# Two blocks of the gate product side by side at the start of the last stage

## The chip, the cores and the metric

The kernel runs on one Trainium2 chip, on eight cores that don't talk to each other. Each core has a TensorE (PE, matrix products into PSUM), a VectorE (DVE), a ScalarE (ACT), a GpSimd (POOL) and a SyncE (SP), which here only issues DMA. Each engine works through its own instructions in order; they meet in semaphores. PSUM has 8 banks of 128 x 512 float32. The metric is device time in microseconds (us), that of the slowest core, as a median of runs.

## What is computed

The input is x of shape (4, 64, 64, 1024): batch, channel, row f, token. Two layers follow each other, each on a group norm of its input.

```python
x = x + conv_attention(gn(x))     # heads mixed from 64 channels, 8 heads, 1024 tokens, out-projection w_out
u = gn(x)
gate = sigmoid(u @ W.T + b)       # W is 1024 x 1024, over the last axis
gated = u * gate
x = x + where(abs(gated) < threshold, 0, gated)
```

A core takes one batch and half of its rows f: an output of 1024 x 2048 (the last axis by row and channel), held transposed, tokens on the partitions. The large product of the second layer is U (1024 x 2048) by W (1024 x 1024). For precision each float32 factor is split into two float16 parts, head (rounded value) and rest (difference), so that one product becomes three: head by head, head by rest, rest by head.

## The kernel before

The program of each core has a statistics stage, the attention of eight heads (up to about 312 us in the profile), and the gate stage, which the change touches in its first part.

The own output o, 1024 tokens by 256 rows of the four column chunks, is first turned by 16 transposes on TensorE (L793) into banks 0 and 1 (b = 0) and 2 and 3 (b = 1). For each chunk cc of 0 to 3 ScalarE copies its head (L984, into `oS`, in wqkH) and VectorE subtracts it for its rest (`own_rest`, L1340). For chunks 1 to 3 six DMA copies each (L501, SP queue) stack these parts into `oN`, after the semaphore `os_lo` of that chunk.

`outproj(cc, k)` is the out-projection of chunk cc for token tile k (128 tokens): two products of 128 x 512 for cc = 0 (L815), two of 96 x 256 for the others (L810), in one of three banks, `4 + n % 3` with n = 8 cc + k. VectorE adds its result to the input, x1 (L1351), in place in `xT`. While this starts, the second norm's sums are mixed (L821, into bank 7), and a chain of short VectorE instructions makes its scale and shift (`finish_norm`), with a root on ScalarE (L986).

ScalarE then makes U (`normalise`, L994), per chunk and token tile. For chunk 0 the heads of odd token tiles are made by ScalarE as well (L998) and their rests by GpSimd (L1083); even tiles have head and rest on VectorE (L1365, L1375). For the later chunks VectorE makes each head, GpSimd each rest.

The gate product runs in 33 pieces n of a chunk cc by a block e of 128 outputs: n = 8 cc + e, the last one cut in two. A unit is eight token tiles of three products (L842), 24 in all, into bank n % 4. Only the first unit of a chunk (e = 0) waits, token tile by token tile, for the rests of U. In the middle of unit n, behind token tile 3, stands `outproj(cc + 1, e)`:

```python
for k in range(TB):
    if k == TB // 2 and cc + 1 < NCH:
        outproj(cc + 1, e)
    if e == 0:
        wait_u_rest(pe, cc, k)
    for l, (wp, gp) in enumerate(((WH, GH), (WH, GL), (WL, GH))):
```

Behind a unit come, in a loop over n that VectorE, ScalarE and GpSimd each have in their own order:

- VectorE: x1 of the next chunk's token tile e (L1351), its head (L1365), the product of U and gate (L1389), the threshold (L1391).
- ScalarE: U of the next chunk's token tile e (L994), the sigmoid of the unit (L1012), the absolute value (L1017).
- GpSimd: the rest of the next chunk's token tile e (L1083), the sum with x1 (L1095), which SP then stores.

`idle_products` (L553) are products whose result nobody reads.

Of the kernel before, what the change touches and what calls it, by code (L numbers as in the profile page):

```python
# [15 lines left out]
ACT = mybir.ActivationFunctionType  # L16
# [3 lines left out]
P = 128  # L20
# [32 lines left out]
ENGINES = 5  # L53
YBUFS = 4
UNITS = NCH * TB
PIECES = UNITS + 1
# [59 lines left out]
def build(nc, x, x_own, weights, setup_weights, w_qk, W, C, out):  # L116
    ctx = ExitStack()
    with ctx:
# [248 lines left out]
        def wait_rest(eng, h, j):  # L367
            if j in POOL_J:
                eng.wait_ge(lo_pool, h * len(POOL_J) + POOL_J.index(j) + 1)
            else:  # L370
                eng.wait_ge(lo_done, h * len(DVE_J) + DVE_J.index(j) + 1)

        def wait_u_rest(eng, cc, k):
# [141 lines left out]
        def _(pe):  # L515
# [275 lines left out]
            for b in range(CB // 2):  # L791
                for k in range(TB):
                    mm = pe.transpose(bank(2 * b + k // 4)[:, (k % 4) * P:(k % 4 + 1) * P],  # L793
                                      xrT[:, k, b * P:(b + 1) * P], ident)
                mm.then_inc(own_rdy, 1)

            def outproj(cc, k):

                n = cc * TB + k
                if k == 0 and cc == 0:  # L800
                    pe.wait_ge(os_lo, 1)
                elif k == 0:
                    pe.wait_ge(on_ld[cc - 1], 6 * 16)
                if n >= 3:
                    pe.wait_ge(x1_done, n - 2)
                if cc:
                    if n == TB:
                        pe.wait_ge(kn_rdy, 3)
                    for r in range(2):
                        mm = pe.matmul(bank(4 + n % 3)[:, r * CH // 2:(r + 1) * CH // 2], oN[2 * (cc - 1) + r][:, k * P:(k + 1) * P],  # L810
                                       KN[:, :, :].rearrange("p f c -> p (f c)"), start=True, stop=True)
                    mm.then_inc(op_rdy, 1)
                    return
                for l, part in enumerate((KH, KL)):
                    mm = pe.matmul(bank(4 + n % 3), oS[:, cc, k * P:(k + 1) * P], part[:, :, :].rearrange("p f c -> p (f c)"),  # L815
                                   start=l == 0, stop=l == 1)
# [4 lines left out]
            pe.matmul(bank(7)[:, 0:2 * TB], gavg, mom[:, :, :].rearrange("p a k -> p (a k)"),  # L821
                      start=True, stop=True).then_inc(gm_rdy, 1)

            for k in range(TB):
                outproj(0, k)


            for n in range(PIECES):
                cc, e, a, z = piece(n)
                s = cc % 2  # L830
                if n >= 4:
                    pe.wait_ge(gate_rdy, n - 3)
                elif n % 2 == 0:

                    pe.wait_ge(os_lo, n + 2)
# [11 lines left out]
        def _(act):  # L847
# [132 lines left out]
            load_table(ACT.Sqrt)  # L980
            for cc in range(NCH):
                rows = slice(64 * (cc % 2), 64 * (cc % 2) + 64)
                act.wait_ge(own_rdy, cc // 2 + 1)
                nc.scalar.activation(oS[rows, cc, :], pair(2 * (cc // 2))[rows, :], ACT.Copy).then_inc(os_hi, 1)  # L984
            act.wait_ge(var_rdy, 2)
# [17 lines left out]
            for k in range(TB):  # L1003
                normalise(0, k)
            for n in range(PIECES):
                cc, e, a, z = piece(n)
# [92 lines left out]
        def _(dve):  # L1099
# [236 lines left out]
            def own_rest(cc):  # L1336

                rows, rest = ((slice(64 * r, 64 * r + 64)) for r in (cc % 2, 1 - cc % 2))
                dve.wait_ge(os_hi, cc + 1)
                nc.vector.tensor_tensor(oS[rest, cc, :], pair(2 * (cc // 2))[rows, :], oS[rows, cc, :],  # L1340
                                        ALU.subtract).then_inc(os_lo, 1)
# [3 lines left out]
            def x1(cc, k):  # L1345
                n = cc * TB + k
                cols = xT[:, k, cc * CH:(cc + 1) * CH]
                if n == 0:
                    dve.wait_ge(xo_ld, 16 * TB)
                dve.wait_ge(op_rdy, n + 1)  # L1350
                nc.vector.scalar_tensor_tensor(out=cols, in0=bank(4 + n % 3), scalar=1.0 / WO_UP, in1=cols,  # L1351
                                               op0=ALU.mult, op1=ALU.add).then_inc(x1_done, 1)

            dve.wait_ge(gm_rdy, 2)
            step(nc.vector.scalar_tensor_tensor(out=gm[:, :, :], in0=bank(7)[:, 0:2 * TB].rearrange("p (a k) -> p a k", a=2),
                                                scalar=1.0 / TOK, in1=first[:, :, :], op0=ALU.mult, op1=ALU.add))
# [21 lines left out]
            for cc in range(2, NCH):  # L1378
                own_rest(cc)
# [77 lines left out]
```

## Time and profile before

| | us |
|---|---|
| median of 3 runs | 506.69 (505.61 to 508.3) |
| the profiled execution | 506.46 |
| its span, slowest core (core 0) | 504.7 |
| spans of the other seven cores | 501.7 to 503.5 |
| TensorE busy | 464.1 |
| VectorE busy | 356.9 |
| ScalarE busy | 309.5 |
| GpSimd busy | 160.8 |

Times in the rows below are counted from the span's start on core 0. Matrix products are pipelined: the difference between two starts is what one costs, and it is shorter than the duration that its row shows. A row in which several instructions are merged (x2, x24) shows the start of the first. The granted clock is a share of TensorE's 2.4 GHz.

### The profile page before, as it was taken

What the parts mean: (1) busy time and instruction counts of PE and PEld (TensorE: products, weight loads), DVE (VectorE), ACT (ScalarE), POOL (GpSimd) and SP (SyncE); (2) the same over time, 40 slices, a digit from 0 to 9 for tenths busy, and PEclk for the clock granted to TensorE, in tenths of its full rate; (3) what the DMA queues carried; (4) which work ended last, traced back from release to release, by engine and by line L of the source; (5) the groups of instructions that cost most, each with busy time, mean ns of one, the idle gap of its engine ahead of it and who ended that gap; (6) DMA issues with size and microseconds to landing.
All of it is one profiled execution on the core that took longest, in us unless ns stands there. A gap on an engine that the chain in (4) does not pass through costs nothing.

```text
span 504.7 us, 9849 instructions; the slowest of 8 cores (501.7 to 504.7 us)
## 1 busy us (share of the span) xinstructions
PE 464.1 (92%) x4004; PEld 255.4 (51%) x4004; DVE 356.9 (71%) x534; ACT 309.5 (61%) x451; POOL 160.8 (32%) x128
## 2 busy tenths in 40 slices
PE   0799879889999999999999998699999999999995
PEld 0333346445666656565656676144444444444444
DVE  1688677999898989898989379986666544443233
ACT  3469846878888888887879756934343433433222
POOL 0000043515151515151515112135454444443222
PEclk9889979999999999999999999799999999999999
DMA  8999926000606050504030720112111111111111
GB/s 222 345 321 322 323 72 118 3 7 2 170 2 169 4 170 2 157 18 87 1 79 3 245 91 1 31 46 80 43 49 57 42 63 43 42 63 42 63 43 64
DMA packets 22845, 46.76 MB, mean 93 GB/s; under 512 B 8768, under 2 KB 11328, under 8 KB 21776
## 3 DMA queue, kind: packets, MB, share of 16 engines
q1 hardware_dynamic: 22800, 46.13, 30.4%
q8 instruction: 32, 0.52, 0.4%
q14 instruction: 13, 0.11, 0.1%
HBM read 34.93 MB, written 8.42 MB: 86 GB/s over the span
## 4 chain that ended last, share of the span: by engine, by line
PE 67%; DVE 20%; ACT 7%; issue 3%; DMA 2%; SPq 0%; DVEq 0%; ACTq 0%
PE ps L842 32%; PE ps L616 7%; DVE area L1254 6%; PE ps L566 4%; ACT area L963 3%; PE ps L645 3%; DVE mxp L1237 3%; PE ps L571 3%; PE ps L712 2%; PE ps L553 2%; DMA xT<-x 2%; ACT area L955 2%; PE ps L689 2%; PE ps L720 2%; PE ps L688 2%
## 5 line engine op out<-in xcount | busy, mean ns | idle before, releaser
L842 PE MATMUL ps<-area,WH 128*128 128x512 f16 (+1 forms) x528 | 153.6, 374 | 0.5 <-DVE area L1375 0.5
L842 PE MATMUL ps<-area,WL 128*128 128x512 f16 (+1 forms) x264 | 98.6, 373 | 0.0
L1038 POOL TENSOR_TENSOR area<-area 128x1024 f16<-128x1024 f32 x24 | 51.7, 2154 | 135.4 <-ACT area L963 135.4
L1237 DVE TENSOR_REDUCE mxp<-ps 128x1 f32<-128x512 f32 x128 | 79.7, 679 | 2.8 <-PE ps L649 2.2
L842 PEld LDWEIGHTS ps<-area,WH 128*128 128x128 f16 x528 | 51.7, 98 | 55.6 <-issue 1.1
L963 ACT ACTIVATE area<-area 128x1024 f16<-128x1024 f32 x64 | 67.6, 1057 | 17.5 <-PE ps L720 16.1
L955 ACT ACTIVATE area<-ps 128x512 f32<-128x512 f32 x128 | 69.0, 587 | 10.0 <-PE ps L693 4.6
L1254 DVE TENSOR_TENSOR area<-area 128x1024 f16<-128x1024 f32 x40 | 57.7, 1441 | 14.8 <-ACT area L963 13.6
L1095 POOL TENSOR_TENSOR yT<-xrT,xT 128x512 f32<-128x512 f32 (+1 forms) x32 | 40.0, 1251 | 80.8 <-DVE xrT L1391 80.8
L1389 DVE TENSOR_TENSOR xrT<-area,yT 128x512 f32<-128x512 f32 (+1 forms) x33 | 34.3, 1038 | 39.6 <-ACT yT L1012 38.3
L645 PE MATMUL ps<-area 112*128 112x512 f16 x128 | 48.0, 381 | 2.3 <-DVE mxp L1237 1.2
L994 ACT ACTIVATE area<-xT,nmr,rstd 128x512 f32<-128x512 f32 x32 | 25.7, 811 | 39.1 <-DVE xT L1351 39.1
L688 PE MATMUL ps<-area 112*128 112x512 f16 x128 | 49.2, 385 | 0.1
L689 PE MATMUL ps<-area 128*128 128x512 f16 x128 | 49.3, 385 | 0.0
L1083 POOL TENSOR_TENSOR area<-area 128x512 f16<-128x512 f32 x28 | 32.3, 1155 | 40.7 <-ACT area L998 20.4
L712 PE MATMUL ps<-area 128*128 128x65 f16 x512 | 41.1, 192 | 2.9 <-DVE xrT L1265 2.8
L1012 ACT ACTIVATE yT<-ps,small_weights 128x512 f32<-128x512 f32 (+1 forms) x33 | 22.1, 669 | 35.2 <-PE ps L842 35.0
L1017 ACT ACTIVATE xrT<-xrT 128x512 f32<-128x512 f32 (+1 forms) x33 | 20.3, 617 | 36.4 <-DVE xrT L1389 36.4
L714 PE MATMUL ps<-area 128*128 128x66 f16 x512 | 41.1, 194 | 0.0
L842 PEld LDWEIGHTS ps<-area,WL 128*128 128x128 f16 x264 | 25.9, 98 | 29.8 <-issue 0.6
L712 PEld LDWEIGHTS ps<-area 128*128 128x128 f16 x512 | 35.5, 98 | 9.9 <-issue 5.9
L1391 DVE SCALAR_TENSOR_TENSOR xrT<-xrT,small_weights 128x512 f32<-128x512 f32 (+1 forms) x33 | 24.3, 736 | 22.6 <-ACT xrT L1017 22.6
(170 smaller groups left out, 770.7 us busy)
## 6 DMA issues: line engine op xcount, KB each, us to landing
xT<-x SPq DMA_DIRECT2D x16, 1024.0 KB, 15.9
xT<-x_own SPq DMA_DIRECT2D x8, 1024.0 KB, 7.9
out<-yT SPq DMA_DIRECT2D x31, 256.0 KB, 2.4
xT<-W SPq DMA_DIRECT2D x8, 512.0 KB, 5.4
WL<-w_qk SPq DMA_DIRECT2D x1, 1792.0 KB, 22.9
area<-bias_vectors SPq DMA_DIRECT2D x16, 96.0 KB, 3.9
area<-area SPq DMA_DIRECT2D x24, 64.0 KB, 2.4
area<-bias_vectors SPq DMA_DIRECT2D x16, 48.0 KB, 6.1
```

Source lines behind the costliest of these rows:

```text
L645: mm = pe.matmul(MB, QA[s][0:KROWS, i * P:(i + 1) * P], KA[s][0:KROWS, half * CH:(half + 1) * CH], start=True, stop=True)
L688: pe.matmul(o, KA[s][0:KROWS, j * P:(j + 1) * P], QA[s][0:KROWS, cols], start=True, stop=False)
L689: mm = pe.matmul(o, KB[s][:, j * P:(j + 1) * P], QB[s][:, cols], start=False, stop=True)
L712: pe.matmul(otile(i, 0, NF + 1), Phi[j % 2][:, cols], V[s][:, j, 0:NF + 1], start=(j == 0 and i % 4 == 0), stop=False, skip_group_check=True)
L714: pe.matmul(otile(i, 0, OW), Phi[j % 2][:, cols], V[s][:, j, VHI:VW], start=False, stop=False, skip_group_check=True)
L842: mm = pe.matmul(bank(n % 4)[:, 0:z - a], wp[:, k, e * P:(e + 1) * P], gp[s][:, k, a:z], start=(k == 0 and l == 0), stop=(k == TB - 1 and ...
L955: nc.scalar.activation(P32[j % 2][:, half * CH:(half + 1) * CH], turn_bank(2 * j + half), ACT.Exp, scale=SCALE).then_inc(e_done, 1)
L963: nc.scalar.activation(Phi[j % 2], P32[j % 2], ACT.Copy).then_inc(hi_done, 1)
L1038: nc.gpsimd.tensor_tensor(Plo[j % 2], P32[j % 2], Phi[j % 2], ALU.subtract).then_inc(lo_pool, 1)
L1095: nc.gpsimd.tensor_tensor(Y[n % YBUFS][:, 0:z - a], gated[n % 2][:, 0:z - a], xT[:, e, cc * CH + a:cc * CH + z], ALU.add).then_inc(y_rdy, 1)
L1237: nc.vector.tensor_reduce(mxp[:, i, half:half + 1], MB, AX.X, ALU.max).then_inc(m_free, 1)
L1254: nc.vector.tensor_tensor(Plo[j % 2], P32[j % 2], Phi[j % 2], ALU.subtract).then_inc(lo_done, 1)
```

## The change

Four things are changed, all in the way into the gate product.

1. TensorE computes units 0 and 1 together, token tile by token tile (`first_units`): for each token tile the head products of both units as soon as the head of U is there, and the products with the rest of U one token tile later. `outproj(0, k + 2)` stands ahead of token tile k. Two idle products stand behind `outproj(0, 1)`.
2. The own output's transposes go to banks 2, 3 (chunks 0 and 1) and 6, 7 (chunks 2 and 3); the sums of the norm go to bank 0; outproj has two banks, 4 and 5, and waits for the x1 of two before.
3. `outproj(1, 0)`, `(1, 1)` and `(1, 2)`, which stood in units 0, 1 and 2, now stand in unit 2 ahead of token tiles 5, 6 and 7. From unit 3 on all is as before.
4. VectorE's `own_rest(1)` stands behind the whole of chunk 0, with (2) and (3); ScalarE copies the heads for chunks 2 and 3 behind its last pass of chunk 0, in place of ahead of the root.

```diff
-            for k in range(TB):
-                outproj(0, k)
-            for n in range(PIECES):
+            outproj(0, 0)
+            outproj(0, 1)
+            idle_products(bank(1), 2)
+            def first_units(k, l, wp, gp):
+                for e in range(FIRST):
+                    mm = pe.matmul(bank(e), wp[:, k, e * P:(e + 1) * P], gp[0][:, k, :],
+                                   start=(k == 0 and l == 0), stop=(k == TB - 1 and l == 2))
+                    if k == TB - 1 and l == 2:
+                        mm.then_inc(mm_rdy, 1)
+            for k in range(TB + 1):
+                if k + 2 < TB:
+                    outproj(0, k + 2)
+                if k < TB:
+                    wait_u_head(pe, k)
+                    first_units(k, 0, WH, GH)
+                    first_units(k, 1, WL, GH)
+                if k:
+                    wait_u_rest(pe, 0, k - 1)
+                    first_units(k - 1, 2, WH, GL)
+            for n in range(FIRST, PIECES):
...
-                    if k == TB // 2 and cc + 1 < NCH:
+                    if k == TB // 2 and n > FIRST and cc + 1 < NCH:
                         outproj(cc + 1, e)
+                    if n == FIRST and k >= TB - 1 - FIRST:
+                        outproj(1, k - TB + 1 + FIRST)
...
-                if n >= 3:
-                    pe.wait_ge(x1_done, n - 2)
+                if n >= 2:
+                    pe.wait_ge(x1_done, n - 1)
...
-            for k in range(1, 4):
-                x1(0, k)
-                if k == 2:
-                    own_rest(1)
+            x1(0, 1)
             for k in range(TB):
                 if k % 2 == 0:
                     head_part(0, k)
                     dve.wait_ge(gh_rdy, k // 2 + 1)
                     nc.vector.tensor_tensor(GL[0][:, k, :], U[0][:, k, :], GH[0][:, k, :], ALU.subtract).then_inc(gl_dve, 1)
-                if k + 4 < TB:
-                    x1(0, k + 4)
-            for cc in range(2, NCH):
+                if k + 2 < TB:
+                    x1(0, k + 2)
+            for cc in range(1, NCH):
                 own_rest(cc)
```

On TensorE, from the middle of unit 0, before: token tiles 2 and 3, and `outproj(1, 0)` (L810) behind them.

```order
L842 MATMUL ps<-area,WH 128x512 [waits u_rest_vector]
L842 MATMUL ps<-area,WH 128x512
L842 MATMUL ps<-area,WL 128x512
L842 MATMUL ps<-area,WH 128x512 [waits u_rest]
L842 MATMUL ps<-area,WH 128x512
L842 MATMUL ps<-area,WL 128x512
L810 MATMUL ps<-KN,wqkL 128x256 [waits stacked_weights,x1_done,o_parts_stacked1]
L810 MATMUL ps<-KN,wqkL 128x256
```

On TensorE now, behind the two idle products: `outproj(0, 2)` and `(0, 3)` (L825), and the token tiles 0 and 1 of units 0 and 1 (L840).

```order
L825 MATMUL ps<-KH,wqkH 128x512 [waits x1_done]
L825 MATMUL ps<-KL,wqkH 128x512
L840 MATMUL ps<-area,WH 128x512 [waits u_head]
L840 MATMUL ps<-area,WH 128x512
L840 MATMUL ps<-area,WL 128x512 x2
L825 MATMUL ps<-KH,wqkH 128x512 [waits x1_done]
L825 MATMUL ps<-KL,wqkH 128x512
L840 MATMUL ps<-area,WH 128x512 [waits u_head_scalar]
L840 MATMUL ps<-area,WH 128x512
L840 MATMUL ps<-area,WL 128x512 x2
L840 MATMUL ps<-area,WH 128x512 [waits u_rest_vector]
L840 MATMUL ps<-area,WH 128x512
```

The products of unit 1 stand among those of unit 0, and each outproj pair of chunk 0 has moved between them. `outproj(1, 0)` (now L820) stands in unit 2 (now L872), 15 products in:

```order
L872 MATMUL ps<-area,WH 128x512 x2
L872 MATMUL ps<-area,WL 128x512
L820 MATMUL ps<-KN,wqkL 128x256 [waits stacked_weights,x1_done,o_parts_stacked1]
L820 MATMUL ps<-KN,wqkL 128x256
L872 MATMUL ps<-area,WH 128x512 x2
L872 MATMUL ps<-area,WL 128x512
L820 MATMUL ps<-KN,wqkL 128x256 [waits x1_done]
L820 MATMUL ps<-KN,wqkL 128x256
```

Behind all of unit 0, all of unit 1 and the first five token tiles of unit 2, then, comes what stood behind four token tiles of unit 0.

On VectorE, the end of chunk 0 and the first round of the loop over units, before (x1 is L1351, the head L1365, the rest L1375, `own_rest` L1340):

```order
L1365 CAST area<-area 128x512 [waits u_ready]
L1375 TENSOR_TENSOR area<-area 128x512 [waits u_head]
L1340 TENSOR_TENSOR wqkH<-ps,wqkH 64x1024 [waits o_parts_head] x2
L1351 SCALAR_TENSOR_TENSOR xT<-ps,xT 128x512 [waits outproj_ready]
L1365 CAST area<-area 128x512 [waits u_ready]
```

and now (x1 L1387, the head L1401, the rest L1408, `own_rest` L1376):

```order
L1387 SCALAR_TENSOR_TENSOR xT<-ps,xT 128x512 [waits outproj_ready] x2
L1401 CAST area<-area 128x512 [waits u_ready]
L1408 TENSOR_TENSOR area<-area 128x512 [waits u_head]
L1376 TENSOR_TENSOR wqkH<-ps,wqkH 64x1024 [waits o_parts_head] x3
L1387 SCALAR_TENSOR_TENSOR xT<-ps,xT 128x512 [waits outproj_ready]
```

`own_rest(1)` has moved from the second x1 of chunk 0 to the end of the chunk.

## Rows read from the trace of the kernel before

**Rows 1.** The page: its first line, and busy time by engine.

```profile
span 504.7 us, 9849 instructions; the slowest of 8 cores (501.7 to 504.7 us)
PE 464.1 (92%) x4004; PEld 255.4 (51%) x4004; DVE 356.9 (71%) x534; ACT 309.5 (61%) x451; POOL 160.8 (32%) x128
```

**Rows 2.** Chain of waits that ended last: start, duration, engine and line.

```profile
332.38 4.06 PE ps L842 x18
336.66 5.18 PE ps L842 x24
342.06 5.18 PE ps L842 x24
```

**Rows 3.** Timeline, TensorE: start, duration, line, tiles; in brackets the wait before.

```profile
107.97 0.42 PE L720 MATMUL ps<-area 128*128 128x66 f16 x8 [1.72 <-DVE area L1254]
...
311.65 1.53 PE L553 MATMUL ps<-pack 128*128 128x384 f32 x4
...
323.94 0.39 PE L815 MATMUL ps<-KH,wqkH 128*128 128x512 f16 x1 [1.37 <-DVE xT L1351]
...
325.86 0.61 PE L815 MATMUL ps<-KH,wqkH 128*128 128x512 f16 x1 [1.32 <-DVE xT L1351]
```

**Rows 4.** Busy time by stretch: length, busy PE, PEld, DVE, ACT, POOL; clock, DMA share, GB/s.

```profile
318.12:321.36 3.24, 3.24 (x8) 1.02 (x9) 2.85 (x13) 2.81 (x5) 0.00 (x0) 0.53 0.00 0
...
325.86:328.70 2.84, 2.84 (x8) 1.04 (x9) 2.81 (x5) 2.58 (x4) 1.38 (x2) 0.53 0.32 78
```

**Rows 5.** Timeline, VectorE: the way in, and one round of the loop.

```profile
321.93 1.23 DVE L1340 TENSOR_TENSOR wqkH<-ps,wqkH 64x1024 f16<-64x1024 f32 x1
...
324.51 0.69 DVE L1375 TENSOR_TENSOR area<-area 128x512 f16<-128x512 f32 x1
...
330.68 1.64 DVE L1375 TENSOR_TENSOR area<-area 128x512 f16<-128x512 f32 x1
...
334.86 0.69 DVE L1351 SCALAR_TENSOR_TENSOR xT<-ps,xT 128x512 f32<-128x512 f32 x1
...
370.84 0.68 DVE L1351 SCALAR_TENSOR_TENSOR xT<-ps,xT 128x512 f32<-128x512 f32 x1
372.40 0.43 DVE L1365 CAST area<-area 128x512 f16<-128x512 f32 x1 [0.88 <-ACT area L994]
372.98 1.64 DVE L1389 TENSOR_TENSOR xrT<-area,yT 128x512 f32<-128x512 f32 x1
375.31 0.75 DVE L1391 SCALAR_TENSOR_TENSOR xrT<-xrT,small_weights 128x512 f32<-128x512 f32 x1 [0.70 <-ACT xrT L1017]
```

**Rows 6.** Timeline, ScalarE: the copies and the root, and the same round.

```profile
314.47 4.14 ACT L984 ACTIVATE wqkH<-ps 64x1024 f16<-64x1024 f32 x4 [2.87 <-PE ps L793]
318.98 0.21 ACT L986 ACTIVATE tiny<-tiny 128x8 f32<-128x8 f32 x1 [0.37 <-DVE tiny L1178]
...
371.56 0.81 ACT L994 ACTIVATE area<-xT,nmr,rstd 128x512 f32<-128x512 f32 x1 [1.42 <-DVE xT L1351]
372.28 0.67 ACT L1012 ACTIVATE yT<-ps,small_weights 128x512 f32<-128x512 f32 x1
374.65 0.63 ACT L1017 ACTIVATE xrT<-xrT 128x512 f32<-128x512 f32 x1 [1.71 <-DVE xrT L1389]
```

**Rows 7.** Timeline, GpSimd: chunk 1's last rest of U.

```profile
372.91 1.16 POOL L1083 TENSOR_TENSOR area<-area 128x512 f16<-128x512 f32 x1 [0.64 <-DVE area L1365]
```

**Rows 8.** Timeline, TensorE: the narrow pair in unit 2, and token tile 7 of unit 8.

```profile
341.68 0.38 PE L810 MATMUL ps<-KN,wqkL 96*128 96x256 f16 x2
...
376.25 0.59 PE L842 MATMUL ps<-area,WH 128*128 128x512 f16 x2
```

**Rows 9.** Timeline, SyncE: issue of the sixth copy of chunk 1's parts.

```profile
326.35 0.59 SPq L501 DMA_DIRECT2D wqkL<-wqkH  x1
```

**Rows 10.** Busy time by stretch (columns as in rows 4), behind chunk 1's copies.

```profile
328.00:328.50 0.50, 0.50 (x3) 0.22 (x2) 0.50 (x2) 0.24 (x2) 0.36 (x1) 0.50 0.00 0
```

**Rows 11.** The gate product by its line: duration in ns, least, median and most.

```profile
L1389 DVE TENSOR_TENSOR xrT<-area,yT x33: 691/693/1640, 337.1 to 500.1; 128x512 f32<-128x512 f32 x31, 128x256 f32<-128x256 f32 x2
```

More of the change, by code:

```diff
@@ L54 @@
 YBUFS = 4
+FIRST = 2
 UNITS = NCH * TB
@@ L371, in wait_rest, with wait_u_head @@
                 eng.wait_ge(lo_done, h * len(DVE_J) + DVE_J.index(j) + 1)
+        OWN_PAIR = (2, 6)
+        def wait_u_head(eng, k):
+            if k % 2 == 0:
+                eng.wait_ge(gh_rdy, k // 2 + 1)
+            else:
+                eng.wait_ge(gh_act, k // 2 + 1)
         def wait_u_rest(eng, cc, k):
@@ L792, in _ @@
                 for k in range(TB):
-                    mm = pe.transpose(bank(2 * b + k // 4)[:, (k % 4) * P:(k % 4 + 1) * P],
+                    mm = pe.transpose(bank(OWN_PAIR[b] + k // 4)[:, (k % 4) * P:(k % 4 + 1) * P],
                                       xrT[:, k, b * P:(b + 1) * P], ident)
@@ L809, in outproj @@
                     for r in range(2):
-                        mm = pe.matmul(bank(4 + n % 3)[:, r * CH // 2:(r + 1) * CH // 2], oN[2 * (cc - 1) + r][:, k * P:(k + 1) * P],
+                        mm = pe.matmul(bank(4 + n % 2)[:, r * CH // 2:(r + 1) * CH // 2], oN[2 * (cc - 1) + r][:, k * P:(k + 1) * P],
                                        KN[:, :, :].rearrange("p f c -> p (f c)"), start=True, stop=True)
@@ L814, in outproj @@
                 for l, part in enumerate((KH, KL)):
-                    mm = pe.matmul(bank(4 + n % 3), oS[:, cc, k * P:(k + 1) * P], part[:, :, :].rearrange("p f c -> p (f c)"),
+                    mm = pe.matmul(bank(4 + n % 2), oS[:, cc, k * P:(k + 1) * P], part[:, :, :].rearrange("p f c -> p (f c)"),
                                    start=l == 0, stop=l == 1)
@@ L832, in _ @@
                     pe.wait_ge(gate_rdy, n - 3)
-                elif n % 2 == 0:
-                    pe.wait_ge(os_lo, n + 2)
+                elif n == 2:
+                    pe.wait_ge(os_lo, 2)
                 for k in range(TB):
-                    if k == TB // 2 and cc + 1 < NCH:
+                    if k == TB // 2 and n > FIRST and cc + 1 < NCH:
                         outproj(cc + 1, e)
+                    if n == FIRST and k >= TB - 1 - FIRST:
+                        outproj(1, k - TB + 1 + FIRST)
                     if e == 0:
@@ L980, in _, with own_head @@
             load_table(ACT.Sqrt)
-            for cc in range(NCH):
+            def own_head(cc):
                 rows = slice(64 * (cc % 2), 64 * (cc % 2) + 64)
                 act.wait_ge(own_rdy, cc // 2 + 1)
-                nc.scalar.activation(oS[rows, cc, :], pair(2 * (cc // 2))[rows, :], ACT.Copy).then_inc(os_hi, 1)
+                nc.scalar.activation(oS[rows, cc, :], pair(OWN_PAIR[cc // 2])[rows, :], ACT.Copy).then_inc(os_hi, 1)
+            own_head(0)
+            own_head(1)
             act.wait_ge(var_rdy, 2)
@@ L1004, in _ @@
                 normalise(0, k)
+            own_head(2)
+            own_head(3)
             for n in range(PIECES):
@@ L1339, in own_rest @@
                 dve.wait_ge(os_hi, cc + 1)
-                nc.vector.tensor_tensor(oS[rest, cc, :], pair(2 * (cc // 2))[rows, :], oS[rows, cc, :],
+                nc.vector.tensor_tensor(oS[rest, cc, :], pair(OWN_PAIR[cc // 2])[rows, :], oS[rows, cc, :],
                                         ALU.subtract).then_inc(os_lo, 1)
@@ L1350, in x1 @@
                 dve.wait_ge(op_rdy, n + 1)
-                nc.vector.scalar_tensor_tensor(out=cols, in0=bank(4 + n % 3), scalar=1.0 / WO_UP, in1=cols,
+                nc.vector.scalar_tensor_tensor(out=cols, in0=bank(4 + n % 2), scalar=1.0 / WO_UP, in1=cols,
                                                op0=ALU.mult, op1=ALU.add).then_inc(x1_done, 1)
             dve.wait_ge(gm_rdy, 2)
-            step(nc.vector.scalar_tensor_tensor(out=gm[:, :, :], in0=bank(7)[:, 0:2 * TB].rearrange("p (a k) -> p a k", a=2),
+            step(nc.vector.scalar_tensor_tensor(out=gm[:, :, :], in0=bank(0)[:, 0:2 * TB].rearrange("p (a k) -> p a k", a=2),
                                                 scalar=1.0 / TOK, in1=first[:, :, :], op0=ALU.mult, op1=ALU.add))
```

2 lines of the change are left out of this document (1 added, 1 removed).

## Prediction

> **What bounds the kernel now.** I read the page first, then the chain of waits, and last the timeline of each engine from 314 to 379 us. The page gives TensorE 92% of the span and VectorE 71% [rows 1], and the changed lines all lie behind 312 us. The profiled execution took 506.46 us and its slowest core spanned 504.7 us [rows 1]: 1.8 us lie outside the span. The chain shows two regimes. From 312 to 332 us it runs mostly over VectorE (the output's split, the second norm, the x1 updates, the heads and rests of U). From 332.38 us to the end it is TensorE without a gap: 5.40 us a unit, which is 24 products of 0.216 us and two narrow ones of chunk c+1, together 0.22 us [rows 2]. So whatever moves TensorE's solid stretch moves the end, one for one.
>
> In the way in TensorE is neither full nor fast. Eight outproj pairs and 18 products of unit 0 lie between 318.12 and 332.38 us, with waits of 1.37 and 1.32 us and two stretches in which the granted clock is 0.53 [rows 3, 4], near the lower of the engine's two levels, and a product starts only every 0.43 us. That is what the change can fill.
>
> But a second engine pair runs close behind. In chunk 0's units each round of VectorE and ScalarE is a serial loop: x1 of chunk 1 (0.68), ScalarE's normalise (0.81), its sigmoid (0.67), VectorE's gate product (1.64), ScalarE's abs (0.63), VectorE's threshold (0.75), then the next x1 [rows 5, 6]. The eight x1 of chunk 1 start from 334.86 to 370.84 us: seven rounds in 35.98 us, 5.14 each. No row in the round names TensorE as what it waited for. This loop is not paced by TensorE; it is paced by itself and by the moment of its first x1. I call that moment D: 334.86 us. The rest of U for chunk 1's last token tile ends on GpSimd 39.21 us behind D, at 372.91 + 1.16 = 374.07 us [rows 7]. TensorE needs it in unit 8, the first of chunk 1, at token tile 7, whose products start at 376.25 us [rows 8]. The slack there is 2.2 us, and it is the only thing that keeps the solid stretch solid.
>
> **The change part by part.** First the front, on TensorE. outproj(0,0) and (0,1) stay at 318.12 to 319.64 us. Two idle products are new. Four instructions of that kind took 1.53 us, about 0.32 each, so two new products (four instructions) cost 1.28 us at the full clock and 2.56 at half; if the clock rises at 321.36 us as now, they end near 321.8 us (bounds 321.0 and 322.2) [rows 3, 4]. Behind them stand six outproj pairs and 48 products, 60 instructions of 0.216 us, 12.95 us. I followed the waits through: each token tile needs 1.73 us of TensorE. Per pair of token tiles VectorE needs two x1, a cast and a rest, 0.68 × 2 + 0.43 + 0.69 = 2.5 us [rows 5], and ScalarE four passes of 0.81, 3.24 us [rows 6], against 3.46 us of TensorE: TensorE is the slowest of the three and doesn't wait. Units 0 and 1 end at 321.8 + 12.95 = 334.75 us. Before, unit 2 began 12 products ahead of the narrow pair at 341.68 us, at 339.09 [rows 8]; the changed order owes two narrow pairs there (0.44). The front gains 339.09 - 334.75 - 0.44 = 3.9 us. This is the hoped-for part.
>
> Second, what the front moves back. own_rest(1), which stood at 321.93 us on VectorE [rows 5], now stands behind the last rest of chunk 0. outproj(0,7) is done 40 instructions behind 321.8, at 330.45; then x1(0,7), the cast and the rest of tile 6 (0.68 + 0.43 + 0.69) end at 332.4, own_rest(1) (1.23) at 333.6 us. Its bound above: a rest that ran beside one on GpSimd took 1.64 instead of 0.69 [rows 5], 0.95 more. Queued behind own_rest(1) are own_rest(2), own_rest(3) and the first x1 of the loop. On the DMA queue the six copies of chunk 1 follow it: before, the last of them was issued at 326.35 us, and from 328.0 the DMA engines were idle, 4.8 us behind the split's end at 323.16 [rows 9, 10]; so now they land at 338.4 us. The two splits behind it (own_head(2) and (3) on ScalarE, 1.04 each [rows 6], and 1.23 each on VectorE) end by 336.2 us and cost nothing as long as those copies land later; without that cover they would set D at 336.2, still 1.3 later than now.
>
> Third, outproj(1,0). It stood in unit 0; now it stands 15 products into unit 2, at 334.75 + 3.24 = 338.0, and waits for the copies until 338.4 us. Its two products need 0.5 us, so the first x1 of the loop starts at 338.95 us: **D moves from 334.86 to 338.95, 4.1 us later.** D can't come before 337.7, whatever the waits: TensorE must first do the idle products (321.0 at best), 60 instructions (12.95), 15 more (3.24) and the two of outproj(1,0) (0.5). The loop's own code is unchanged, and with it the 39.21 us to the last rest of chunk 1.
>
> Fourth, what is late next. outproj(1,3) now waits for x1(1,1) (two banks in place of three), D + 5.14 + 0.69 = 344.8, where its turn comes at 343.6: 1.2 us. Then unit 8 at token tile 7: its turn comes at 373.95, the rest is ready at 338.95 + 39.21 = 378.2. TensorE waits 4.2 us. The whole front gain is gone, and the tile starts 378.2 - 376.25 = **1.9 us later than before**. Bounds: 0.7 (D at 337.7) and 2.9 (the slower rest).
>
> Fifth, the clock. A wait of 1.72 us at 106 us left the next products at full clock; the waits of 1.37 and 1.32 us close together were followed by a granted clock of 0.53 for 2.84 us [rows 3, 4]. A wait of 4.2 us is longer than either, so I expect one stretch at half speed behind it: half of 2.84 to 3.24 us, 1.4 to 1.6; I take 1.6. Bounds 0 and 3.2 (two such stretches).
>
> The Trainium skill bears on this last step: "TensorE: Matmul & The Clock Gate", section "HAM oscillation — how this bites in real kernels", tells of a kernel whose waits between bursts are long enough to send the engine back to half rate, every time. By that rule the sum is 3.5; by the row of the 1.72 us wait alone it would be 1.9. No row of the kernel before has a dense stretch cut by a 4 us wait.
>
> The transposes in other banks are as many as before and wait for the same. Two copies in place of four ahead of the root gain nothing: ScalarE already waited 0.37 us for the variance behind them [rows 6].
>
> Sum: 506.46 + 1.9 + 1.6 = 510.0 us. The median of the runs is 506.69, 0.2 above the profiled one; I leave it at 510.0.
>
> **The rivals.** (a) The loop catches up by itself: **faster**. The gate product costs 1.64 in the loop but 0.69 in most of its 33 rows [rows 11]; in the loop GpSimd's rest starts at 372.91, the gate product at 372.98 [rows 5, 7]. If that overlap ended, a round would fall to 4.2 us. The point from which it decides is 5.14 - 4.2/7 = 4.54 us a round: then no wait is left and the full 3.9 us come through, 502.6 us. Against it: nothing in the round is edited, and both wait for the same ScalarE rows as before.
>
> (b) The wait in unit 8 comes, but the clock holds: 506.46 + 1.9 = 508.4, from 507.2 to 509.2.
>
> (c) The front is slower than I have it (VectorE or ScalarE, not TensorE, sets its pace, copies land later, two stretches at half speed): each microsecond in D is a microsecond at the end; above 512.2.
>
> (d) The change does nothing: front gain and later D cancel inside the slack. That asks for D below 337.1 us, under the 337.7 from above; 506.5 us.
>
> **How the numbers follow.** A measurement of this kernel tells about 0.5% from no change, 2.5 us. The main case, 509.2 to 512.2 us, gets 0.60; (b) 0.21; (a) 0.07; (c) 0.08; (d) 0.04. Slower by over 0.5% is main and (c), 0.68; within it (b) and (d), 0.25; faster (a), 0.07. The range takes the main case and (b): 507.2 to 512.2, 0.81 of the chance.
>
> **What would show it.** In the changed profile: units 0 and 1 end near 334.8 us, counted from the same first outproj at 318.1; the first x1 of the loop starts 20.8 us behind that outproj, where it was 16.7; the rounds stay at 5.14; a wait of about 4 us in unit 8 on GpSimd's rest, with a half-clock stretch behind it; no wait after. It would be wrong if the rounds shrink, if the copies land early and D is under 338, or if unit 8 shows no wait.

## The result and the profile after

The changed kernel takes 511.54 us (510.29 to 512.31), the one before 506.69 (505.61 to 508.3), five runs each. Executions, and cores of a profile, in which a die ran slower at a lower clock are left out here and below (one run of after). The ratio is 1.0088 [1.0057, 1.0119]: slower, by 4.85 us between the medians. The prediction was 510.0, from 507.2 to 512.2.

The profiled execution took 511.54 us. Its page begins:

```profile
span 509.8 us, 9856 instructions; the slowest of 8 cores (506.3 to 509.8 us)
...
PE 466.2 (91%) x4008; PEld 256.9 (50%) x4008; DVE 356.9 (70%) x534; ACT 309.8 (61%) x451; POOL 161.0 (32%) x128
...
L872 PE MATMUL ps<-area,WH 128*128 128x512 f16 (+1 forms) x496 | 144.6, 375 | 4.0 <-POOL area L1119 4.0
```

The span is 5.1 us longer than that of [rows 1], and the line of the units has 4.0 us of idle time in front of one instruction, which waited for GpSimd's rest of U. The slowest core is now core 6. It comes to the stage at the same time as core 0 before (first outproj at 318.06 against 318.12), so its times can be laid beside the rows of before as they are. TensorE's timeline on core 6 (start, duration, line, tiles, and in brackets the wait before):

```profile
318.06 0.50 PE L825 MATMUL ps<-KH,wqkH 128*128 128x512 f16 x1 [0.85 <-DVE wqkH L1376]
...
319.63 2.44 PE L563 MATMUL ps<-pack 128*128 128x384 f32 x4
...
334.86 0.59 PE L872 MATMUL ps<-area,WH 128*128 128x512 f16 x2
...
339.85 0.39 PE L820 MATMUL ps<-KN,wqkL 96*128 96x256 f16 x2 [1.58 <-DMA wqkL<-wqkH]
...
346.16 0.39 PE L820 MATMUL ps<-KN,wqkL 96*128 96x256 f16 x2 [0.94 <-DVE xT L1387]
...
379.54 0.97 PE L872 MATMUL ps<-area,WH 128*128 128x512 f16 x2 [4.03 <-POOL area L1119]
...
384.47 0.38 PE L820 MATMUL ps<-KN,wqkL 96*128 96x256 f16 x2
```

The way in runs as planned on this core: units 0 and 1 are done at 334.86 us. On the six cores 0 to 5 it differs: there the clock is up earlier, the two idle products end 1.7 us sooner, and TensorE then waits for VectorE's first head of U, as on core 0 (first outproj at 316.14):

```profile
319.94 0.60 PE L840 MATMUL ps<-area,WH 128*128 128x512 f16 x2 [1.05 <-DVE area L1401]
```

Units 0 and 1 end 16.3 us behind the first outproj on core 0, and 16.8 on core 6. Behind the way in TensorE waits three times on core 6, 1.58 us for the copies at `outproj(1, 0)`, 0.94 at `outproj(1, 3)`, and 4.03 in unit 8 at token tile 7 (the other seven cores: 1.3 to 1.7, 0.95 and 4.0), which now starts at 379.54, 3.29 us later than in [rows 8].

VectorE on core 6, from the split of chunk 1's output to the first x1 of the loop, and the last x1 of chunk 1:

```profile
332.53 1.23 DVE L1376 TENSOR_TENSOR wqkH<-ps,wqkH 64x1024 f16<-64x1024 f32 x1
...
340.27 0.69 DVE L1387 SCALAR_TENSOR_TENSOR xT<-ps,xT 128x512 f32<-128x512 f32 x1 [3.73 <-PE ps L820]
...
376.26 0.68 DVE L1387 SCALAR_TENSOR_TENSOR xT<-ps,xT 128x512 f32<-128x512 f32 x1
```

D, the first x1 of the loop, is at 340.27 in place of 334.86 [rows 5], 5.4 us later; from it to the last x1 of chunk 1 it is 35.99 us, where it was 35.98. The loop is the same, only started later. GpSimd's last rest for chunk 1 (the timeline of core 6) answers to [rows 7]:

```profile
378.33 1.15 POOL L1119 TENSOR_TENSOR area<-area 128x512 f16<-128x512 f32 x1 [0.65 <-DVE area L1401]
```

The copies in between are in the chain of waits (start, duration, engine, line):

```profile
335.69 1.45 SPq L511
...
337.81 1.99 DMA wqkL<-wqkH
...
379.54 5.10 PE ps L872 x15
384.85 5.18 PE ps L872 x24
```

The fourth copy's issue took 1.45 us; the other issues took about 0.59, as in [rows 9]. The sixth landed 1.99 us behind its issue. From the start of the 15 products behind the long wait to the narrow pair at 384.47 it is 4.93 us, where 15 products of 0.216 us take 3.24. The busy time by stretch says why (length, busy PE, PEld, DVE, ACT, POOL; clock, DMA share, GB/s), in the way in and behind the wait:

```profile
322.50:335.10 12.60, 12.60 (x61) 5.59 (x59) 9.57 (x15) 9.49 (x12) 4.64 (x4) 1.00 0.01 1
...
379.54:384.85 5.31, 5.31 (x18) 2.20 (x19) 3.58 (x5) 2.02 (x3) 2.42 (x2) 0.68 0.22 49
```

The way in has a solid TensorE at full clock in place of the stretches at 0.53 in [rows 4]. Behind the wait the granted clock is 0.68 on the mean.

### The profile page after: what moved, and what is told of

The parts are those of the page before. It is cut to its first block, busy times and chain, and to the rows that moved or that the text cites. A ratio compares the mean times of both kernels' runs of the same rounds, so it can differ in the third digit from the quotient of the medians.

```text
span 509.8 us, 9856 instructions; the slowest of 8 cores (506.3 to 509.8 us)
## 1 busy us (share of the span) xinstructions
PE 466.2 (91%) x4008; PEld 256.9 (50%) x4008; DVE 356.9 (70%) x534; ACT 309.8 (61%) x451; POOL 161.0 (32%) x128
## 4 chain that ended last, share of the span: by engine, by line
PE 62%; DVE 21%; ACT 9%; issue 4%; DMA 2%; SPq 1%; POOL 0%; ACTq 0%; DVEq 0%; POOLq 0%
PE ps L872 24%; PE ps L626 7%; DVE area L1290 6%; PE ps L576 4%; PE ps L655 3%; ACT area L993 3%; DVE mxp L1273 3%; PE ps L581 3%; PE ps L563 2%; DVE xrT L1422 2%; PE ps L722 2%; PE ps L699 2%; PE ps L698 2%; DMA xT<-x 2%; ACT area L985 2%
## 5 line engine op out<-in xcount | busy, mean ns | idle before, releaser
L872 PE MATMUL ps<-area,WH 128*128 128x512 f16 (+1 forms) x496 | 144.6, 375 | 4.0 <-POOL area L1119 4.0
L872 PE MATMUL ps<-area,WL 128*128 128x512 f16 (+1 forms) x248 | 92.9, 374 | 0.0
L872 PEld LDWEIGHTS ps<-area,WH 128*128 128x128 f16 x496 | 48.6, 98 | 55.4 <-POOL area L1119 4.5
L1422 DVE TENSOR_TENSOR xrT<-area,yT 128x512 f32<-128x512 f32 (+1 forms) x33 | 35.8, 1084 | 37.8 <-ACT yT L1048 36.3
L1048 ACT ACTIVATE yT<-ps,small_weights 128x512 f32<-128x512 f32 (+1 forms) x33 | 22.1, 669 | 33.4 <-PE ps L872 33.4
L1424 DVE SCALAR_TENSOR_TENSOR xrT<-xrT,small_weights 128x512 f32<-128x512 f32 (+1 forms) x33 | 24.2, 735 | 22.6 <-ACT xrT L1053 22.6
L872 PEld LDWEIGHTS ps<-area,WL 128*128 128x128 f16 x248 | 24.4, 98 | 28.1 <-issue 0.8
```

What stands on the lines that cost most here:

```text
L872: mm = pe.matmul(bank(n % 4)[:, 0:z - a], wp[:, k, e * P:(e + 1) * P], gp[s][:, k, a:z], start=(k == 0 and l == 0), stop=(k == TB - 1 and ...
L1422: nc.vector.tensor_tensor(g, U[cc % 2][:, e, a:z], gate[n % 2][:, 0:z - a], ALU.mult).then_inc(gd_rdy, 1)
```

## The experiments

All kernels below compute the whole output. The cores come to the last stage at different times, and these differ between executions, so beside the run times I compare one number per core: the time from the first outproj of the stage to the end of the core's span, called **the stage's length** here. Its median over the cores is 186.56 us before (186.17 to 186.86) and 191.83 after (191.00 to 192.07): +5.3. Two kernels below whose end doesn't move, run on two chips, come to 186.70 and 186.50, so differences of 0.2 us say nothing. D is also counted from that first outproj: 16.5 to 16.7 us before, 21.5 to 22.2 after.

### The later start of the loop, alone

Two kernels leave the kernel before as it is and only delay D, by 3 or 8 VectorE reductions whose result nobody reads:

```diff
+            for i in range(3):      # b2_late_long: range(8)
+                nc.vector.tensor_reduce(mxp[:, i, 0:1], xT[:, TB - 1, 0:CH], AX.X, ALU.max)
             for n in range(PIECES):
```

> The kernel before with three idle reductions on VectorE (about 0.61 us each) ahead of the loop's first x1, nothing else: the loop starts 1.8 us later. Theory (2.2 us of slack stand between the loop and TensorE in unit 8): nothing waits, the time from the first outproj to the end stays at 186.2 to 186.9 us per core; same as before within 0.2%. Rival (the loop is on the path already, or it isn't tied to TensorE's time by a fixed slack): 1.8 us more.

> The same with eight reductions: the loop starts 4.9 us later than before, about as late as in the changed kernel, while the front is that of before. Theory: token tile 7 of unit 8 waits 4.9 - 2.2 = 2.7 us for GpSimd's rest; the end comes 2.7 us later, and 1.4 to 1.7 more where the clock falls behind that wait: +2.7 to +4.4 us. The changed kernel's whole loss (5.2 us per core from the first outproj to the end) is then this late start, and its denser front gives nothing back. Rival (the loss comes from the front or from units 0 and 1 side by side): +0 to +1 us.

VectorE in the timeline of b1_late_short (core 1), and of b2_late_long (core 5):

```profile
333.16 1.87 DVE L1381 TENSOR_REDUCE mxp<-xT 128x1 f32<-128x512 f32 x3
335.05 0.69 DVE L1351 SCALAR_TENSOR_TENSOR xT<-ps,xT 128x512 f32<-128x512 f32 x1
```

```profile
336.35 4.83 DVE L1381 TENSOR_REDUCE mxp<-xT 128x1 f32<-128x512 f32 x8
```

With D 1.87 us later nothing happens: no wait in unit 8, a stage of 186.70 us, ratio 1.0007 [0.9983, 1.0032]. With D 4.83 later TensorE waits in unit 8, on core 5 as follows, and keeps its clock (timeline, then the stretch behind the wait, columns as above):

```profile
380.46 0.60 PE L842 MATMUL ps<-area,WH 128*128 128x512 f16 x2 [1.90 <-POOL area L1083]
```

```profile
380.50:384.00 3.50, 3.50 (x18) 1.70 (x19) 1.92 (x4) 1.60 (x3) 1.27 (x1) 1.00 0.00 0
```

The stage is 189.04 us long, +2.5, and the ratio 1.0067 [1.0045, 1.0089]. So the later D alone makes the kernel slower, with nothing else changed; the price is D's delay less the slack, 4.83 - 2.2 = 2.6. After has D 5.3 later on the median (21.8 against 16.5), which less the same slack is 3.1.

### The clock behind the long wait

In e1_fill, five idle products stand ahead of token tile 7 of unit 8, inside the time that TensorE would wait:

```diff
+                    if n == TB and k == TB - 1:
+                        pe.wait_ge(os_lo, NCH)
+                        idle_products(bank(6), 5)
                     if e == 0:
                         wait_u_rest(pe, cc, k)
```

> The changed kernel with five idle products put ahead of token tile 7 of unit 8, into the bank of the turned output that is free by then: 3.2 us of work inside the 4.0 us wait for GpSimd's rest, so nothing is late by it. Theory (the wait costs its length and, on top, a stretch at half clock behind it): the rest comes at the same time, about 379.5 us on the slowest core, the clock stays up, and the 15 products behind it take 3.2 us in place of 4.9: 1.7 us less than the changed kernel's 511.5, 509.8 us (3.4 less on cores that had two low stretches). Rival (the clock is set by something else, the wait is all there is): 511.5 us, with the low stretch still there.

Core 3, TensorE in the timeline, then the stretch behind the wait:

```profile
375.35 3.39 PE L563 MATMUL ps<-pack 128*128 128x384 f32 x10
379.57 0.61 PE L875 MATMUL ps<-area,WH 128*128 128x512 f16 x2 [0.83 <-POOL area L1122]
...
382.82 0.38 PE L820 MATMUL ps<-KN,wqkL 96*128 96x256 f16 x2
```

```profile
379.57:384.85 5.28, 5.28 (x26) 2.52 (x27) 3.55 (x5) 2.02 (x3) 2.42 (x2) 1.00 0.13 50
```

The tile comes no earlier, but the clock is 1.00 behind it; the narrow pair follows 3.25 us behind the tile, where it was 4.93 on core 6 of after. The stage is 189.72 us long, 2.1 shorter than after's, though D happens to be 0.3 later (22.1 against 21.8). Counted from the tile to the core's end, which D doesn't touch, it is 128.4 us in place of 130.6, and 128.5 before: the fallen clock costs 2.2. The run times can't part this kernel from after (ratio to before 1.0067 [1.0046, 1.0088]); the times on eight cores can. Together with b2_late_long the whole is accounted for: about 3.1 for the later D and 2.2 for the clock make the 5.3 us.

A second look at the clock is taken in the way in. a1_no_idle is after without the two idle products behind `outproj(0, 1)`:

```diff
             outproj(0, 1)
-            idle_products(bank(1), 2)
```

> The changed kernel without the two idle products. Theory (the front's pace is TensorE's, but the loop's first x1 waits for the split, its copies and outproj(1,0)): units 0 and 1 end up to 1.3 us earlier if the clock stays up, the split follows the x1 that TensorE lets go, so the loop's first x1 comes up to 1.3 us earlier, and the end with it; where the clock isn't up without them, nothing is gained. From the first outproj to the end 190.5 to 191.9 us, against 191.8. Rival (the idle products are what costs): 187 us or less.

Core 0, timeline and stretch:

```profile
319.10 1.04 PE L839 MATMUL ps<-area,WH 128*128 128x512 f16 x2 [1.29 <-DVE area L1400]
```

```profile
318.50:321.50 3.00, 2.40 (x6) 0.89 (x7) 1.72 (x3) 2.31 (x4) 1.15 (x1) 0.50 0.00 0
```

TensorE waits for the heads of U and runs at 0.50; on four cores D comes 21.2 to 24.2 us behind the first outproj and the stage is 190.56 to 195.10 us long. There is no run time for it. I had expected 190.5 to 191.9. Three of the four cores are 1.1 to 3.3 above after's median, the fourth is 1.3 below it. So the idle products are not what costs in after (that would have been 187 or less); that they pay is seen on three cores of one execution only.

### What sets D

e2_split_early takes back part 4 of the change on VectorE alone:

```diff
                 if k + 2 < TB:
                     x1(0, k + 2)
-            for cc in range(1, NCH):
+                if k == 1:
+                    own_rest(1)
+            for cc in range(2, NCH):
                 own_rest(cc)
```

> The changed kernel with own_rest(1) back in the front, behind x1(0,3); the rest of the order as changed. Theory (the first x1 of the loop waits for the copies of chunk 1's parts, which wait for this split): the copies have long landed, outproj(1,0) starts in its turn at 338.1 us of the slowest core instead of 339.85, the whole loop runs 1.7 us earlier, and so does the end: 509.8 us. Rival (TensorE's own place for outproj(1,0) decides, the copies hardly): 511.5 us, within 0.5. A further possibility: the 1.23 us of the split now lie on VectorE's way in and hold TensorE up there; then units 0 and 1 end later than 335.3 us.

Core 1, TensorE:

```profile
325.34 0.60 PE L840 MATMUL ps<-area,WH 128*128 128x512 f16 x2 [0.78 <-DVE area L1401]
...
338.27 0.38 PE L820 MATMUL ps<-KN,wqkL 96*128 96x256 f16 x2
```

The copies are there in time, and `outproj(1, 0)` no longer waits. But its place in TensorE's order is no earlier, and the split on VectorE, now among chunk 0's heads, makes TensorE wait 0.78 us in the way in. D comes 21.14 to 21.61 us behind the first outproj, 0.4 earlier than in after, and the wait in unit 8 is still 4.03. The stage is 191.3 us long (-0.5 where I had expected -1.7), the ratio 1.0082 [1.0052, 1.0112]. The split with its copies was one of two things that held D; right behind it stood the other, TensorE's own place for `outproj(1, 0)`.

So both must be moved. In e4_outproj_early `outproj(1, 0)` and `(1, 1)` stand in the way in, the split early as above, and the parts of chunks 2 and 3 later (their splits in rounds 0 and 10 of the loop, behind x1; ScalarE's copies and SP's DMAs, left out here, to match), so that they don't stand ahead of the loop:

```diff
-                if k + 2 < TB:
-                    outproj(0, k + 2)
+                if k < TB:
+                    outproj((k + 2) // TB, (k + 2) % TB)
...
-                    if k == TB // 2 and n > FIRST and cc + 1 < NCH:
+                    if k == TB // 2 and cc + 1 < NCH:
                         outproj(cc + 1, e)
-                    if n == FIRST and k >= TB - 1 - FIRST:
-                        outproj(1, k - TB + 1 + FIRST)
...
+                    if n in (0, 10):
+                        own_rest(2 if n == 0 else 3)
```

> Units 0 and 1 side by side as in the changed kernel, but outproj(1,0) and (1,1) stand among the last token tiles of the front and (1,2) in unit 2 at its usual place; own_rest(1) behind x1(0,3); own_rest(2) behind the first x1 of the loop, (3) in round 10, with their head copies and the stacking copies moved accordingly. Theory (the time of the loop's first x1, D, decides): x1(1,0) starts near 332.5 us, the first sigmoid waits for unit 0 until 335.3, so the loop runs as if D were 334 in place of 340.3; token tile 7 of unit 8 finds its rest at 373.2, its turn is at 372.4: a wait of 0.8 us, clock up: 3.1 us less than before, 503.4 us. Rival (units side by side are themselves the loss, or the front can't carry the extra work): 507 us or more, with units 0 and 1 ending past 336 us.

Core 1, TensorE:

```profile
326.56 0.60 PE L844 MATMUL ps<-area,WH 128*128 128x512 f16 x2 [0.78 <-DVE area L1404]
...
374.41 0.61 PE L874 MATMUL ps<-area,WH 128*128 128x512 f16 x2 [0.37 <-POOL area L1122]
```

D comes 15.0 to 15.5 us behind the first outproj, the wait in unit 8 is 0.37, the stage 184.49 us long: 2.1 shorter than before, 7.3 shorter than after. The ratio to before is 0.9959 [0.9934, 0.9984]. I had expected 3.1, with a wait of 0.8 in unit 8. That wait is shorter than expected; most of what is missing is the 0.78 us wait in the way in, the same that e2_split_early shows.

That wait is VectorE's: the split stood between the heads of the first token tiles. e7_late_split_only puts it one pair of tiles later, and `outproj(1, 0)` with it:

```diff
-                if k < TB:
-                    outproj((k + 2) // TB, (k + 2) % TB)
+                if k + 2 < TB or k + 1 >= TB:
+                    outproj(0 if k + 2 < TB else 1, k + 2 if k + 2 < TB else k - TB + 1)
...
+                if k == 3:
+                    own_rest(1)
                 if k + 2 < TB:
                     x1(0, k + 2)
-                if k == 1:
-                    own_rest(1)
```

> The kernel with outproj(1,0) in the front and own_rest(1) ahead of x1(0,5), but GpSimd's rests at once behind the head, as in the changed kernel: rounds of 5.14 us. Theory: the front ends 0.8 us earlier than with the split behind x1(0,3), the first sigmoid and with it the loop too, and unit 8 waits the same 0.4 us: 183.7 us from the first outproj to the end of the core, 0.8 less than 184.5, 0.6% less than before. Rival (the gain of the kernel that had both, 182.3 to 182.8 us on its undisturbed cores, was all the shorter round): 184.5.

The wait of 0.78 us is gone, and unit 8 has none (what is left is the 1.05 us for VectorE's first head, on four of the eight cores). The stage is 182.77 us long (182.3 to 183.2), 3.8 shorter than before. Its two run times are 500.28 and 503.38, too few for an interval. This is as much as the front gain of 3.9 us that the prediction worked out, and it comes through once D is early.

It is also 0.9 us less than the 183.7 that I had expected, with a wait of 0.4 in unit 8. Why there is none can be seen in the first round of the loop, VectorE and GpSimd on core 1:

```profile
333.26 0.69 DVE L1427 TENSOR_TENSOR xrT<-area,yT 128x512 f32<-128x512 f32 x1
```

```profile
333.28 1.69 POOL L1122 TENSOR_TENSOR area<-area 128x512 f16<-128x512 f32 x1 [1.81 <-DVE area L1404]
```

Here the gate product started 0.02 us ahead of the rest and took 0.69, and the rest took 1.69 in place of 1.16. This first round is 4.64 us long, the later ones 5.14, and the last rest is ready 0.2 us before TensorE asks for it. The half microsecond was not planned.

### Can the loop be made shorter?

The prediction's rival (a) was that a round shrinks. In e3_rest_behind_gate a wait makes it so: GpSimd's rest starts only when VectorE has made the gate product of that round.

```diff
+                    pool.wait_ge(gd_rdy, n + 1)
                     rest(cc + 1, e)
```

> The changed kernel in which GpSimd starts each rest of U of the later chunks only behind the gate product of the same round on VectorE. Theory (the serial round of VectorE and ScalarE sets the time of unit 8): the gate product falls from 1.64 to 0.69 us, the threshold may then wait for GpSimd up to 0.35; a round takes 4.2 to 4.6 us in place of 5.14, seven rounds save 4 to 6.6 us, the last rest comes 0.8 later in its round, the wait in unit 8 nearly goes and the half clock with it: 505 to 507 us. Rival (the wait in unit 8 is for something else, or the round is paced by TensorE): 511.5 us or more.

VectorE, GpSimd and TensorE on core 0, whose first outproj is at 321.02:

```profile
345.48 0.69 DVE L1423 TENSOR_TENSOR xrT<-area,yT 128x512 f32<-128x512 f32 x1 [0.29 <-ACT yT L1048]
346.87 1.08 DVE L1425 SCALAR_TENSOR_TENSOR xrT<-xrT,small_weights 128x512 f32<-128x512 f32 x1 [0.70 <-ACT xrT L1053]
```

```profile
346.25 1.16 POOL L1119 TENSOR_TENSOR area<-area 128x512 f16<-128x512 f32 x1 [9.06 <-DVE xrT L1423]
```

```profile
379.18 0.61 PE L872 MATMUL ps<-area,WH 128*128 128x512 f16 x2 [1.22 <-POOL area L1119]
```

The gate product takes 0.69 us in place of 1.64 [rows 11], the threshold behind it, now beside GpSimd's rest, 1.08 in place of 0.75 [rows 5]. Both changes are of one kind. The Trainium skill, "SBUF — State Buffer", section "Who interferes with whom", says that a VectorE operation with two inputs in SBUF and a GpSimd one that reads SBUF exclude each other, and that the later one stands still until the earlier is done; the gate product agrees: it began 0.07 us behind the rest [rows 5, 7] and ended 0.55 us behind its end, about its own 0.69. The round falls from 5.14 to 4.53 us on every core (the first one to 4.68), the wait in unit 8 from 4.03 to 1.23, and the clock holds. The stage is 186.39 us long, 5.4 less than after's. There is only one run time, 509.48: its slowest core came to the stage at 321.02, about 3 us later than any core of before or after.

That a wait is left at 4.53 us a round has two reasons. The seven rounds take 31.87 us in place of 35.99 and save 4.12, but the last rest starts 2.91 us behind its x1 (375.06, 377.97) where it was 2.07 [rows 5, 7], so 0.84 goes back. And TensorE's own turn comes 0.47 earlier, as its wait at `outproj(1, 3)` is 0.48 in place of 0.94. That makes 2.81, from 4.03 to 1.22.

b3_rest_behind_gate is the same line in the kernel before.

> The kernel before with GpSimd's rests of the later chunks behind the gate product. Theory (before, the loop of VectorE and ScalarE isn't on the path): the rounds fall from 5.14 to 4.53 us, the slack in unit 8 grows from 2.2 to 6 us, and the time stays the same, 186.2 to 186.9 us from the first outproj to the end, within 0.2%. Rival (the loop holds the kernel before as well): 2 us less or more.

Core 1, VectorE: the second to fourth x1 of the loop, and the gate product of the fourth round:

```profile
336.74 0.68 DVE L1352 SCALAR_TENSOR_TENSOR xT<-ps,xT 128x512 f32<-128x512 f32 x1
...
341.28 0.68 DVE L1352 SCALAR_TENSOR_TENSOR xT<-ps,xT 128x512 f32<-128x512 f32 x1
...
345.81 0.68 DVE L1352 SCALAR_TENSOR_TENSOR xT<-ps,xT 128x512 f32<-128x512 f32 x1
...
348.01 0.69 DVE L1390 TENSOR_TENSOR xrT<-area,yT 128x512 f32<-128x512 f32 x1 [0.21 <-ACT yT L1012]
```

Rounds of 4.54 and 4.53 us follow each other, then the loop has caught up with TensorE and goes at its 5.40. I had expected 4.53 throughout and a slack of 6 us in unit 8; the time is as expected. The stage is 186.50 us long, the ratio 1.0002 [0.9973, 1.0032]. A shorter round is worth nothing in the kernel before: the loop wasn't on its path, it stood 2.2 us away from it.

### The version that beats both

e6_front_late_split and e8_both_again are one kernel, e7_late_split_only with the wait of e3_rest_behind_gate, run on two chips.

> The kernel with outproj(1,0) in the front, with own_rest(1) ahead of x1(0,5), where VectorE waits 1.04 us anyway, outproj(1,0) and (1,1) ahead of token tile 7 and behind it, and GpSimd's rests behind the gate product. Theory: the front loses its 0.78 us wait for VectorE, the rounds are 4.53 us, unit 8 waits for nothing, TensorE has no gap from the front to the end: from the first outproj to the end 1.1 to 1.3 us less than the 184.5 with outproj(1,0) early, 183.2 to 183.5; about 3.2 us less than before, 0.6%. Rival (a shorter round leads nowhere or the later split's copies hold outproj(1,0)): 184.5 or more, with a wait named DMA in the front.

> The kernel with outproj(1,0) in the front, the split ahead of x1(0,5) and GpSimd's rests behind the gate product once more, for its time beside the others: 182.3 to 182.8 us from the first outproj to the end of an undisturbed core, 4 us less than before, 0.8%. If its denser run of products keeps bringing the lower clock on some cores, that eats more than it gives, and the version with the rests at once is the better one.

The first gave one time, 506.21 us, and stages of 182.3 to 182.8 on four cores. The second gave six times, 501.08 us (500.22 to 506.17), ratio to before 0.9899 [0.9854, 0.9944], and stages of 182.34 us: 4.2 shorter than before and 9.5 shorter than after. The ratio stands for about 5 us; the 4.2 us of the stage lie within its interval. Its chain of waits on core 1, TensorE (start, duration):

```profile
331.00 2.59 PE ps L844 x12
...
338.57 5.18 PE ps L874 x24
343.98 5.18 PE ps L874 x24
...
376.39 5.18 PE ps L874 x24
```

The units follow each other at 5.40 us from the way in on. Against e7_late_split_only the shorter round adds 0.4 us of stage, within what the cores of a kernel differ by; most of the gain is the way in.

| kernel | D behind the first outproj | wait in unit 8 | stage, median | ratio to before |
|---|---|---|---|---|
| before | 16.5 to 16.7 | none | 186.56 | |
| after | 21.5 to 22.2 | 4.03 | 191.83 | 1.0088 [1.0057, 1.0119] |
| b1_late_short | 18.4 | none | 186.70 | 1.0007 [0.9983, 1.0032] |
| b2_late_long | 21.3 to 21.7 | 1.6 to 2.55 | 189.04 | 1.0067 [1.0045, 1.0089] |
| e1_fill | 21.5 to 22.6 | 0.8 | 189.72 | 1.0067 [1.0046, 1.0088] |
| a1_no_idle (four cores) | 21.2 to 24.2 | 3.5 to 4.05 | 190.56 to 195.10 | none |
| e2_split_early | 21.1 to 21.6 | 4.03 | 191.3 | 1.0082 [1.0052, 1.0112] |
| e3_rest_behind_gate | 21.4 to 22.4 | 1.23 | 186.39 | none |
| e4_outproj_early | 15.0 to 15.5 | 0.37 | 184.49 | 0.9959 [0.9934, 0.9984] |
| e7_late_split_only | 15.0 to 15.5 | none | 182.77 | none |
| b3_rest_behind_gate | 16.5 | none | 186.50 | 1.0002 [0.9973, 1.0032] |
| e6_front_late_split (four cores) | 15.0 to 15.5 | none | 182.3 to 182.8 | none |
| e8_both_again | 15.0 to 15.5 | none | 182.34 | 0.9899 [0.9854, 0.9944] |

## Why the prediction held, and where it missed

**The bound and the slack: held.** b1_late_short and b2_late_long bear out a loop about 2.2 us away from the path, whose start then moves the end; b3_rest_behind_gate shows that it wasn't on the path before.

**The front: held, with one wait overlooked.** Units 0 and 1 ended at 334.86 (334.75), and e7_late_split_only brings 3.8 of the 3.9 us to the end of the kernel. "TensorE is the slowest of the three and doesn't wait" is wrong for six of the eight cores: it waited 1.05 us there for the first head of U. It cost nothing against the sum, as the idle products, priced mostly at half clock, ran at full clock on those cores.

**What the front moves back: the mechanism held, D was mis-sized.** The split ended at 333.76 (333.6). The step that failed is the time of the copies, "so now they land at 338.4 us": they landed at 339.80. Of this 0.86 is the long issue. 0.4 is an error in how I read the trace: I took the moment from which the DMA engines were idle, 328.0 [rows 10], for the moment at which the waiting engine is released. By the 1.99 us from issue to landing that the chain shows, the old copies landed at 326.35 + 2.0 = 328.3, 5.2 us behind the split and not 4.8. The rest is the split's 0.16. `outproj(1, 0)` then waited 1.58 us, D was 340.27 (338.95), and the delay 5.4 us (4.1). The bounds of this step had a slower rest in them and no slower copy.

**What is late next: held.** `outproj(1, 3)` waited 0.94 (1.2), the rounds took 5.14 us, token tile 7 came 39.27 us behind D (39.21) and waited 4.03 (4.2). The wait is nearly as predicted though D was not, since TensorE's own turn in unit 8 was later as well, by its wait for the copies. The tile came 3.3 us later than before (1.9, and above the bounds of 0.7 to 2.9): D's error, handed on one for one.

**The clock: held, with a second low stretch on half of the cores.** It fell behind the 4.03 us wait on every core; on core 6 the narrow pair behind it came 4.98 us later than before, where the tile was 3.29 late: 1.7 (1.6). Over all cores e1_fill gives 2.2: on four the narrow pair came 4.7 to 4.9 us behind the tile, on the other four 5.8 to 6.0 (core 1: clock 0.58 over 6.2 us), where 3.24 is the full clock. The upper bound of 3.2, two such stretches, covered that. The row of 1.72 us [rows 3] and b2_late_long's waits of up to 2.55 us left it up. The Trainium skill's rule ("TensorE: Matmul & The Clock Gate", section "HAM oscillation — how this bites in real kernels"), that waits between bursts send the engine back to half rate, is borne out by the long wait.

**The sum.** 3.3 + 1.7 = 5.0 in place of 1.9 + 1.6 = 3.5, against 5.1 in the span. The time fell into the main case, 0.7 us under its upper end; the range had room for the 1.4 us error in D, but not for its reason.

**The rivals.** (a) did not happen. Its mechanism is real: e3_rest_behind_gate gets 4.53 us a round, but only by an edit that the change doesn't have, and then it is worth less than (a) had it, since the rest itself starts later; the wait it leaves is 1.23, not nought. (b) fell with the clock. (c) is partly what came: later copies and, on some cores, two low stretches. (d) fell: D came 21.5 us behind the first outproj at the least, where it asked for under 19.0.

**Open.** Why the issue of the fourth copy took 1.45 us. Every core of after has one issue of 1.2 to 1.5 us among the first six copies; in the kernel before the longest issue of that set is 0.59. It goes with the late place of the copies: the runs with chunk 1's split at the end of chunk 0 (e1_fill, e3_rest_behind_gate, a1_no_idle) have such an issue on every core too (0.9 to 1.9 us), and in e2_split_early, e4_outproj_early and e7_late_split_only, where the same copies are issued earlier, none of the six is over 0.6. What stands in their way there stays open.

## What to carry to other kernels

Before work is packed into a gap, find the serial loop on the other engines that starts behind it, and write down its slack: when it delivers, and when the busy engine asks. Here a gain of 3.9 us was real and worth nothing, as the feeder of a loop with 2.2 us of slack was moved 5.4 us back; with the feeder moved forward instead (and GpSimd's rests held back, a small part of it), the kernel is about 1% faster than before. A transfer's end is the moment at which its waiter is released, not the moment at which the DMA engines fall idle.

## What was unexpected in the hardware

- Adding a wait shortened a loop of three engines: with GpSimd's rest held back behind VectorE's gate product, the gate product took 0.69 us in place of 1.64, the threshold 1.08 in place of 0.75, and the round 4.53 in place of 5.14. In e7_late_split_only a start 0.02 us ahead of GpSimd did the same for one round.
- A break of up to 2.55 us in a dense stretch of products left TensorE's clock up, one of 4.03 us didn't, on all eight cores; how long it then stayed low differed by core (0.68 over 5.3 us on core 6, 0.58 over 6.2 us on core 1).
- One issue of a DMA like its neighbours took 1.2 to 1.5 us in place of 0.59, on every core of after; with the same copies issued some 8 us earlier (e2_split_early) it didn't.
